# Loading the two operands of the down stage on their own, and preparing down weights one piece at a time

## The chip, the cores and the metric

The kernel runs on one core of a Trainium2 chip. The metric is the time of one execution in device microseconds, the median of three runs. TensorE (PE) multiplies matrices, ScalarE (ACT), VectorE (DVE) and GpSimd (POOL) do elementwise work, and SyncE (SP) issues most of the transfers; ScalarE issues the stores of the output.

## The reference

A conditioned normalisation is followed by a quantised feed-forward network, with a residual at the end. The batch has 16 sequences of 512 tokens of width 512; the inner width is 1536. Only the feed-forward part matters here:

```python
def _L0_ffn_ref(x, w_gate, w_up, w_down):
    x = act_qdq(x)                                  # 16 bit, one scale per tensor
    up = act_qdq(x @ lpbq_dequant(w_up).T)          # weights: 4 bit, a scale per block of 32
    gate = act_qdq(x @ lpbq_dequant(w_gate).T)
    sig = fixed_qdq_u16(jax.nn.sigmoid(gate))
    gate = act_qdq(gate * sig)
    o = act_qdq(gate * up)
    return o @ lpbq_dequant(w_down).T
x = x + _L0_ffn_ref(_L0_cond_ref(x, ...), ...)
```

Each `act_qdq` needs the largest value of a whole tensor before it can quantise anything. That is why the kernel runs in stages and keeps results in DRAM between them.

## The kernel before

There are four stages: the normalisation (0 to 230 us of the profile), the gate product (230 to 715), the up product with the gate's sigmoid (715 to 1222) and the down product (1222 to 1808). Every engine has a program written out by hand, in order, with semaphores between the engines. An instruction that waits holds up everything behind it on its engine. A wait on SP holds up all later transfers of SP.

**Gate stage.** 24 steps n (`NSG`), three for each pair of batches (`part = n % 3`). The products of a pair use a seven-product (Strassen) scheme: `product(n, k)` are 12 matmuls, and DVE sums the results into the quadrants with `c11`, `c12`, `c21`, `c22` (L1205, two instructions each) in a buffer from which SP stores them with `store_gate(n, u)` (L463). In steps 12 to 23 the same engines also prepare the up and down weights in items t, listed in `items_at`. Items 8 to 19 are the twelve pieces of the down weights. For one piece, SP loads weights (L401) and scales (L404) in `load_item(t)`, DVE quantises them in `w_quant_u(t)` (L1085, L1087), POOL makes four combinations (L634 to L639), ACT rounds to f16 (L712), POOL computes the remainder (L644), and SP stores the piece to `wdn_scr` in `spill_unit` (L410). There are two buffers for pieces, so `load_item(t + 2)` first waits for piece t, stores the piece that shares its buffer, waits until the store has landed, and only then issues its loads. Before the change steps 18 to 23 take two pieces each, both between DVE's `c11(n)` and `c22(n)`.

**Down stage.** There are 48 chunks n of 128x2048 (`NCH`), six for each pair i of batches; chunks 6i to 6i+5 belong to pair i. For each chunk SP loads the gate product (`gin2`, int16, 0.5 MB) and the up result (`pin2`, f32, 1 MB). ACT quantises the up result in `quant_up(n)` (L918) into one of three buffers `uq`, DVE multiplies it with the gate product in `quant_o(n)` (L1486), ACT takes the upper half in `upper_o(n)` (two instructions, L951 and L953), DVE the lower half in `lower_o(n)` (L1491). For chunks 0 to 2 DVE does the last three by itself (`whole_o`, L1500 to L1513). DVE builds the operands of the other products in `combine_o(i, n, c)` (L1534). TensorE runs, for each pair from 1 on, product 4 of the pair before and then products 1, 7, 2, 6, 5 and 3; each has 36 matmuls (L1815 to L1817) in three parts c. Products 1, 6 and 5 share one bank, and `carry_out(i, 0..2)` on ACT (L966) copies it out after each of them; product 5 waits for the carry of product 6 (`carry_out(i, 1)`). POOL adds the carries to the residual x (`pad`, L677), `result` on DVE (L1543) makes the output quadrants c11, c22, c12, c21, and `store_out` on ACT's queue (L937) stores them. The buffers `xr` hold x on its way in and the results on their way out; `load_x` (L572) fills them.

The order on ACT in pair i from 1 on, with n0 = 6i + 6: `quant_up(n0+1)`, `quant_up(n0+2)`, stores of c12 and c21 of the pair before, `upper_o(n0)`, `carry_out(i, 0)`, `upper_o(n0+1)`, `quant_up(n0+3)`, `upper_o(n0+2)`, `quant_up(n0+4)`, `quant_up(n0+5)`, store of c11, `carry_out(i, 1)`, `upper_o(n0+3)`, `upper_o(n0+4)`, `carry_out(i, 2)`, `upper_o(n0+5)`, store of c22, `quant_up(n0+6)`.

In the kernel before, both loads of a chunk wait for the product of the chunk two before:

```python
for n in range(2, NCH):
    sp.wait_ge(e_oq, n - 1)          # quant_o(n-2) is done
    load_gu(n, n % 2, e_in)          # both operands, one semaphore
```

Of the kernel before, what the change touches and what calls it, by code (L numbers as in the profile page):

```python
# [6 lines left out]
ALU = mybir.AluOpType  # L7
# [3 lines left out]
P = 128  # L11
# [30 lines left out]
NQ = 2 * B  # L42
XR = 7
MARGIN = -36000.0


def adaln_ffn(nc, x, xT, ids, wd_dn, wu_dn, upb, cols, wnat, wtr, out):
# [9 lines left out]
    with ExitStack() as ctx:  # L57
# [108 lines left out]
        def m_slot(n, cols_, dt):  # L166
# [29 lines left out]
        prod = m_slot(4, CH, F32)  # L196
        uq.append(carve(wgf, 20480, CH, I16))
        o_mem = [carve(hmem, 24576 + n * 8192, 2 * CH, F16) for n in range(5)] + \
                [carve(wgf, n * 8192, 2 * CH, F16) for n in range(2)] + \
# [68 lines left out]
        om_ok, oma_ok = sem("om_ok"), sem("oma_ok")  # L268
        e_in, e_uq, e_oq, e_hi, e_split, e_first = pair("e_in"), sem("e_uq"), sem("e_oq"), sem("e_hi"), sem("e_split"), sem("e_first")
        e_up, d_t, d_copy, d_add, d_out = sem("e_up"), sem("d_t"), sem("d_copy"), sem("d_add"), sem("d_out")  # L270
# [10 lines left out]
        items_at = {12 + 3 * n + c: t for n in range(2) for c, t in enumerate(((4 * n,), (4 * n + 1, 4 * n + 2), (4 * n + 3,)))}  # L281
        items_at.update({18 + n: (NUH + 2 * n, NUH + 2 * n + 1) for n in range(6)})

# [55 lines left out]
        def _(sp):  # L339
# [46 lines left out]
            def load_item(t):  # L386

                p = t % 2
                if t >= 2:
                    sp.wait_ge(prep_lo, NG + t - 1)  # L390
                if t >= NUH + 2:
                    spill_unit(t - 2 - NUH)
                    sp.wait_ge(wdn_out, 32 * (t - 1 - NUH))
                if t < NUH:
                    s, cs, (w, r, s_) = t // 2, slice(t % 2 * HS, (t % 2 + 1) * HS), prep[p][:3]
                    sp.dma_start(w, wtr[s][:, cs]).then_inc(prep_in[p], 16)
                else:
                    s, cs, r, s_ = NSL + (t - NUH) // 3, slice((t - NUH) % 3 * UC, ((t - NUH) % 3 + 1) * UC), unit_r[p], unit_s[p]
                    for n in range(4):
                        at = cs.start + n * P  # L400
                        sp.dma_start(mat(p, 2 * n), wtr[s][:, at:at + P]).then_inc(prep_in[p], 16)  # L401
                for dst, rows in ((r, r_rows), (s_, s_rows)):
                    for q in range(4):
                        sp.dma_start(dst[32 * q:32 * q + 32, :],  # L404
                                     rows[s, q, cs].partition_broadcast(BLK)).then_inc(prep_in[p], 16)
# [60 lines left out]
            for n in range(NSG - 1):  # L466
                if n > 0:
                    store_gate(n - 1, 1)
                if n == 4:
                    sp.wait_ge(hqa_ok, len(quant_act))  # L470
                    load_blocks(1, 1)
                if n in (6, 7):
                    load_blocks(1, 2, ((0,), (1, 2))[n - 6])
                if n == 11:
                    spill_scales()
                    load_item(0)
                    load_item(1)
                for t in items_at.get(n - 1, ()):
                    load_item(t + 2)
                if n > 0:  # L480
                    store_gate(n - 1, 0)
            store_gate(NSG - 2, 1)
            for t in items_at[NSG - 2]:
                load_item(t + 2)
# [43 lines left out]
            with sp.Fori(0, B // 2 - 1) as i:  # L528
                for m in range(6):
                    up_chunk(6 * i + m, m, 3 * i + m // 2, False)  # L530
            def load_gu(n, p, done):
                sp.dma_start(gin2[p], g_scr[n]).then_inc(done[p], 16)
                sp.dma_start(pin2[p], up_scr[n]).then_inc(done[p], 16)

# [4 lines left out]
            sp.wait_ge(gq_ok, NCH)  # L539
            load_gu(0, 0, e_in)  # L540
            sp.wait_ge(gg_ok, NCH)
# [15 lines left out]
            for q in range(2):  # L557
                for dst, scr in ((p_top, up_scr), (g_top, g_scr)):
                    sp.dma_start(dst[:, halves[q]], scr[bass.ds(at, 1), :, halves[q]].rearrange("a p n -> p (a n)")).then_inc(top_in[q], 16)
            load_gu(1, 1, e_in)  # L560
            sp.wait_ge(flag2_ok, 1)
# [12 lines left out]
            for n in range(2, NCH):  # L574
                sp.wait_ge(e_oq, n - 1)
                load_gu(n, n % 2, e_in)
                i, r = n // 6, n % 6
                if n == 2:
                    load_x(0, "c11")
                    load_x(0, "c21")  # L580
                if n == 4:
                    load_x(0, "c22")
                    load_x(0, "c12")
                if i > 0 and r == 2:
                    load_x(i, "c11")
                    load_x(i, "c22")
                if i > 0 and r == 3:
                    load_x(i, "c12")
                if i > 0 and r == 5:
                    load_x(i, "c21")  # L590
            for n in range(XR):
# [95 lines left out]
        def _(act):  # L687
# [124 lines left out]
            for n in range(NSG):  # L812
                i, part = n // NG, n % NG
                if n == 0:
                    quant_h(1)
                first_copy(n)
                if n == 0:
                    upper_m(0, 6)
                    upper_m(0, 5)
                    quant_h(3)  # L820
                elif part == 0:
                    upper_m(i, 7)
                    upper_m(i, 3)
                elif part == 2 and n < NSG - 1:
                    upper_m(i + 1, 1)
                elif part == 2:
                    act.wait_ge(p_done[1], 2 * NSG)
                    upper_h(0, 0)
# [16 lines left out]
                if n < 4:  # L845
                    for j in ((7, 15), (12, 4), (8, 9), (10, 11))[n]:
                        quant_h(j)
                for t in items_at.get(n, ()):
                    w_upper_u(t)
# [64 lines left out]
            def quant_up(n):  # L914

                act.wait_ge(e_in[n % 2], 32 * (n // 2) + 32)
                wait(act, e_split, n - 2)
                nc.scalar.activation(uq[n % 3], pin2[n % 2], ACT.Identity, scale=k("cu")).then_inc(e_uq, 1)  # L918
# [105 lines left out]
        def _(dve):  # L1024
# [51 lines left out]
            def w_quant_u(t):  # L1076

                p = t % 2
                dve.wait_ge(prep_in[p], 144 * min(t // 2 + 1, NUH // 2) + 192 * max(t // 2 + 1 - NUH // 2, 0))
                if t < NUH:  # L1080
# [192 lines left out]
            for n in range(NSG):  # L1273
# [39 lines left out]
                if n == 10:  # L1313
                    scales_second(1, 1, 2)
                for t in items_at.get(n, ()):
                    w_quant_u(t)
                c22(n)
                if n == 0:
                    lower_m(0, 4)
# [163 lines left out]
            def quant_o(n):  # L1483

                dve.wait_ge(e_uq, n + 1)
                V.scalar_tensor_tensor(uq[n % 3], gin2[n % 2], k("cO"), uq[n % 3], ALU.mult, ALU.mult).then_inc(e_oq, 1)  # L1486

# [6 lines left out]
            def whole_o(n, parts):  # L1494

                dve.wait_ge(e_uq, n + 1)
                for v in parts:
                    q, hi, lo = uq[n % 3][:, v], o_both(n)[:, 0, v], o_both(n)[:, 1, v]
                    at_end = v.stop == CH
                    quant = V.scalar_tensor_tensor(q, gin2[n % 2][:, v], k("cO"), q, ALU.mult, ALU.mult)  # L1500
                    if at_end:
# [394 lines left out]
```

## Time and profile before

| | us |
|---|---|
| median of three runs | 1805.3 (1804.91 to 1805.36) |
| profiled execution, its own time | 1810.05 |
| its span, from the first to the last instruction | 1808.2 |
| TensorE busy | 1637.7 (91%) |
| VectorE busy | 1371.4 (76%) |
| ScalarE busy | 1002.2 (55%) |
| GpSimd busy | 194.0 (11%) |
| mean granted TensorE clock | 0.955 of full speed |

The profile is one execution. Busy time is an average over stages with different limits, so the stage in question has to be read by itself.

### The profile page before, as it was taken

The numbers are of one execution on the slowest core, as the hardware profiler recorded it, in microseconds if no ns is written. First come the engines' busy times: TensorE is split into PE (matmuls) and PEld (weight loads), VectorE is DVE, ScalarE is ACT, GpSimd is POOL, SyncE is SP. The second block draws the span as 40 slices with busy tenths as digits, with TensorE's granted clock in tenths as the row PEclk, the third lists the DMA queues.
The fourth block names the chain that finished last, engine by engine and source line by source line (L and its number), as shares of the span: only waits on it lengthen the run. The fifth ranks groups of instructions, "written<-read, shape, count | busy, mean of one in ns | idle before, by whom it ended". The sixth has DMA issues, their size and how long they took to land.

```text
span 1808.2 us, 19929 instructions
## 1 busy us (share of the span) xinstructions
PE 1637.7 (91%) x7212; PEld 735.4 (41%) x7212; DVE 1371.4 (76%) x1510; ACT 1002.2 (55%) x794; POOL 194.0 (11%) x145
## 2 busy tenths in 40 slices
PE   8998999999999777999999999997466977977989
PEld 3444444444444332444444444443122433433434
DVE  4976787997999565888888888886676786776762
ACT  2574665332333222878788778772566556557540
POOL 1142000000112223000000000000011111111121
PEclk9999999999999988999999999999788989988999
DMA  9654214444565446877777777887456446546521
GB/s 355 223 186 158 82 47 155 171 180 151 176 198 187 171 163 214 316 252 256 254 245 257 260 245 255 299 287 258 180 178 248 182 175 256 192 175 261 194 87 47
DMA packets 112430, 369.63 MB, mean 204 GB/s; under 512 B 13218, under 2 KB 22994, under 8 KB 92898
## 3 DMA queue, kind: packets, MB, share of 16 engines
q1 hardware_dynamic: 103634, 351.87, 55.5%
q10 hardware_dynamic: 8720, 16.78, 2.5%
q8 instruction: 43, 0.70, 0.2%
q14 instruction: 33, 0.27, 0.0%
HBM read 220.08 MB, written 148.53 MB: 204 GB/s over the span
## 4 chain that ended last, share of the span: by engine, by line
PE 64%; DVE 14%; DMA 8%; ACT 5%; issue 5%; SPq 4%; POOL 1%; ACTq 0%; DVEq 0%; POOLq 0%
PE psum L1719 9%; PE psum L1720 9%; PE psum L1721 9%; PE psum L1763 6%; PE psum L1764 6%; PE psum L1765 6%; DMA hmem<-up_scr 5%; PE psum L1815 4%; PE psum L1816 4%; PE psum L1817 4%; PE psum L1640 3%; DVE wgs L1486 3%; DVE hmem L1534 2%; PE psum L1627 2%; DMA wdn_scr<-hmem 2%
## 5 line engine op out<-in xcount | busy, mean ns | idle before, releaser
L1815 PE MATMUL psum<-hmem 128*128 128x512 f16 x612 | 241.0, 394 | 109.1 <-ACT hmem L966 67.7
L1763 PE MATMUL psum<-hmem,wgs 128*128 128x512 f16 x672 | 259.2, 386 | 37.1 <-DVE gpos L1205 23.3
L1719 PE MATMUL psum<-hmem 128*128 128x512 f16 x768 | 291.1, 379 | 0.0
L1720 PE MATMUL psum<-hmem 128*128 128x512 f16 x768 | 291.1, 379 | 0.0
L1721 PE MATMUL psum<-hmem 128*128 128x512 f16 x768 | 291.1, 379 | 0.0
L1764 PE MATMUL psum<-hmem,wgs 128*128 128x512 f16 x672 | 258.9, 385 | 0.0
L1765 PE MATMUL psum<-hmem,wgs 128*128 128x512 f16 x672 | 258.3, 384 | 0.0
L1816 PE MATMUL psum<-hmem 128*128 128x512 f16 x612 | 240.5, 393 | 0.0
L1817 PE MATMUL psum<-hmem 128*128 128x512 f16 x612 | 239.6, 392 | 0.0
L918 ACT ACTIVATE wgs<-hmem,K 128x2048 int16<-128x2048 f32 x48 | 95.5, 1999 | 190.0 <-DMA hmem<-up_scr 180.1
L1394 DVE TENSOR_REDUCE umax<-hmem 128x2048 f32 (+1 forms) x47 | 107.4, 2286 | 62.0 <-ACT wgs L885 56.2
L1205 DVE CUSTOM_DVE_ANT_0 hmem<-psum,hmem 128x512 f32<-128x512 f32 x192 | 126.8, 686 | 32.6 <-PE psum L1765 31.1
L1815 PEld LDWEIGHTS psum<-hmem 128*128 128x128 f16 x612 | 61.5, 101 | 192.3 <-issue 100.7
L758 ACT ACTIVATE hmem<-psum 128x2048 f32<-128x2048 f32 x47 | 88.2, 1877 | 90.5 <-PE psum L1721 90.5
L1491 DVE SCALAR_TENSOR_TENSOR hmem<-wgs,hmem 128x2048 f16<-128x2048 int16 x35 | 84.2, 2407 | 57.7 <-ACT hmem L953 57.4
L1763 PEld LDWEIGHTS psum<-hmem,wgs 128*128 128x128 f16 x672 | 66.5, 99 | 123.0 <-issue 33.0
L1227 DVE TENSOR_REDUCE gabs<-hmem 128x1 f32<-128x1024 f32 x96 | 112.6, 1214 | 3.3
L1486 DVE SCALAR_TENSOR_TENSOR wgs<-wgs,K 128x2048 int16<-128x2048 int16 x45 | 104.9, 2343 | 10.1 <-ACT wgs L918 10.1
L1719 PEld LDWEIGHTS psum<-hmem 128*128 128x128 f16 x768 | 75.1, 98 | 90.7 <-issue 0.2
L1721 PEld LDWEIGHTS psum<-hmem 128*128 128x128 f16 x768 | 75.1, 98 | 90.6
L1720 PEld LDWEIGHTS psum<-hmem 128*128 128x128 f16 x768 | 75.1, 98 | 90.6
L1534 DVE TENSOR_TENSOR hmem<-hmem 128x2048 f16<-128x2048 f16 x71 | 97.1, 1398 | 19.5 <-PE psum L1817 19.4
(184 smaller groups left out, 2535.1 us busy)
## 6 DMA issues: line engine op xcount, KB each, us to landing
gate_scr<-hmem SPq DMA_DIRECT2D x48, 1024.0 KB, 4.6
hmem<-gate_scr SPq DMA_DIRECT2D x48, 1024.0 KB, 7.7
hmem<-up_scr SPq DMA_DIRECT2D x48, 1024.0 KB, 6.3
up_scr<-hmem SPq DMA_DIRECT2D x47, 1024.0 KB, 4.8
wgs<-g_scr SPq DMA_DIRECT2D x48, 512.0 KB, 4.0
hmem<-xT_in SPq DMA_DIRECT2D x16, 1024.0 KB, 5.5
hmem<-x_in SPq DMA_DIRECT2D x16, 1024.0 KB, 6.4
hmem<-xT_in SPq DMA_DIRECT2D x32, 512.0 KB, 7.0
```

The costliest lines, as they stand in the source:

```text
L1205: V.tensor_tensor_reduce(view[:, at * S:(at + 1) * S], bank[:, g, :], view[:, copy_at * S:(copy_at + 1) * S], 1.0, 0.0, ALU.add, ALU.max, ...
L1486: V.scalar_tensor_tensor(uq[n % 3], gin2[n % 2], k("cO"), uq[n % 3], ALU.mult, ALU.mult).then_inc(e_oq, 1)
L1534: V.tensor_tensor(dst, a, b, op).then_inc(d_t, 1)
L1719: T.matmul(half[m % 2][:, o, :], hi, ah, start=(kt == 0), stop=False)
L1720: T.matmul(half[m % 2][:, o, :], hi, al, start=False, stop=False)
L1721: last = T.matmul(half[m % 2][:, o, :], lo, ah, start=False, stop=(kt == HK - 1))
L1763: T.matmul(bank[:, g, :], hi, mh, start=first, stop=False, skip_group_check=chained)
L1764: T.matmul(bank[:, g, :], hi, ml, start=False, stop=False, skip_group_check=chained)
L1765: last = T.matmul(bank[:, g, :], lo, mh, start=False, stop=(kt == 1), skip_group_check=chained)
L1815: T.matmul(bank[:, g, :], hi, mh, start=first, stop=False, skip_group_check=chained)
L1816: T.matmul(bank[:, g, :], hi, ml, start=False, stop=False, skip_group_check=chained)
L1817: last = T.matmul(bank[:, g, :], lo, mh, start=False, stop=end, skip_group_check=chained)
```

## The change

In the down stage the two loads of a chunk get a semaphore each and are issued on their own. The up result is loaded once `quant_up(n-2)` has read the buffer; the gate product gets a third buffer and is loaded once `quant_o(n-3)` is done. `quant_up` waits for the up result alone, `quant_o` and `whole_o` also for the gate product. The third buffer takes the place of one of the seven `xr`, and the loads of x move to other chunks: in pair 0 one chunk later, c12 from r = 3 to r = 5, c21 to the first chunk of the next pair.

In the gate stage the pieces of the down weights begin in step 17 and are taken one by one: of the two items of a step the first stays where it was (`early_items`), the second (`late_items`) goes behind `c22(n)` on DVE, behind `first_copy(n+1)` on ACT and behind the second `store_gate` on SP. Step 23 has one item. The four loads of a piece's weights become one transfer.

```diff
-XR = 7
+XR = 6
...
+        gin2.append(carve(hmem, M0 + 16384 + XR * 4096, CH, I16))
...
-        items_at.update({18 + n: (NUH + 2 * n, NUH + 2 * n + 1) for n in range(6)})
+        items_at[17] = (NUH - 1, NUH)
+        items_at.update({18 + n: (NUH + 2 * n + 1, NUH + 2 * n + 2) for n in range(5)})
+        items_at[NSG - 1] = (NUH + NU - 1,)
+
+        def early_items(n):
+            return items_at.get(n, ())[:1]
+
+        def late_items(n):
+            return items_at.get(n, ())[1:]
...
-                    for n in range(4):
-                        at = cs.start + n * P
-                        sp.dma_start(mat(p, 2 * n), wtr[s][:, at:at + P]).then_inc(prep_in[p], 16)
+                    sp.dma_start(blocks_of(mats[p])[:, 0:7:2, :], blocks_of(wtr[s][:, cs])).then_inc(prep_in[p], 16)
...
-                for t in items_at.get(n - 1, ()):
+                for t in early_items(n - 1):
                     load_item(t + 2)
                 if n > 0:
                     store_gate(n - 1, 0)
+                for t in late_items(n - 1):
+                    load_item(t + 2)
             store_gate(NSG - 2, 1)
-            for t in items_at[NSG - 2]:
+            for t in early_items(NSG - 2):
                 load_item(t + 2)
...
-            def load_gu(n, p, done):
-                sp.dma_start(gin2[p], g_scr[n]).then_inc(done[p], 16)
-                sp.dma_start(pin2[p], up_scr[n]).then_inc(done[p], 16)
+            def load_up(n):
+                sp.dma_start(pin2[n % 2], up_scr[n]).then_inc(e_pin[n % 2], 16)
+
+            def load_gate_product(n):
+                sp.dma_start(gin2[n % 3], g_scr[n]).then_inc(e_in[n % 3], 16)
...
             for n in range(2, NCH):
-                sp.wait_ge(e_oq, n - 1)
-                load_gu(n, n % 2, e_in)
+                sp.wait_ge(e_uq, n - 1)
+                load_up(n)
+                wait(sp, e_oq, n - 2)
+                load_gate_product(n)
                 i, r = n // 6, n % 6
-                if n == 2:
+                if n == 3:
                     load_x(0, "c11")
                     load_x(0, "c21")
-                if n == 4:
+                if n == 5:
                     load_x(0, "c22")
                     load_x(0, "c12")
                 if i > 0 and r == 2:
                     load_x(i, "c11")
                     load_x(i, "c22")
-                if i > 0 and r == 3:
+                if i > 0 and r == 5:
                     load_x(i, "c12")
-                if i > 0 and r == 5:
-                    load_x(i, "c21")
+                if i > 1 and r == 0:
+                    load_x(i - 1, "c21")
+            load_x(B // 2 - 1, "c21")
...
                 first_copy(n)
+                for t in late_items(n - 1):
+                    w_upper_u(t)
...
-                for t in items_at.get(n, ()):
+                for t in early_items(n):
                     w_upper_u(t)
...
-                act.wait_ge(e_in[n % 2], 32 * (n // 2) + 32)
+                act.wait_ge(e_pin[n % 2], 16 * (n // 2) + 16)
                 wait(act, e_split, n - 2)
...
-                for t in items_at.get(n, ()):
+                for t in early_items(n):
                     w_quant_u(t)
                 c22(n)
+                for t in late_items(n):
+                    w_quant_u(t)
...
             def quant_o(n):
 
+                dve.wait_ge(e_in[n % 3], 16 * (n // 3) + 16)
                 dve.wait_ge(e_uq, n + 1)
-                V.scalar_tensor_tensor(uq[n % 3], gin2[n % 2], k("cO"), uq[n % 3], ALU.mult, ALU.mult).then_inc(e_oq, 1)
+                V.scalar_tensor_tensor(uq[n % 3], gin2[n % 3], k("cO"), uq[n % 3], ALU.mult, ALU.mult).then_inc(e_oq, 1)
```

## Rows read from the trace of the kernel before

**Rows 1.** Windows by stage: stretch, length, busy us and instructions per engine, clock, DMA

```profile
745.00:1215.00 470.00, 470.00 (x2179) 213.09 (x2178) 390.57 (x290) 376.42 (x198) 0.00 (x0) 1.00 0.78 263
...
1465.00:1531.00 66.00, 56.70 (x255) 25.19 (x254) 48.74 (x28) 39.34 (x25) 10.65 (x5) 0.94 0.56 210
```

**Rows 2.** Waits, whole span: engine and line, releaser, us in total, times, longest

```profile
ACT wgs L918 <- DMA hmem<-up_scr: 180.1, 30, 17.5
...
PE psum L1815 <- ACT hmem L966: 67.7, 7, 13.1
```

**Rows 3.** Chain that ended last, pair 3 (1492 to 1528 us): start, us, what

```profile
1492.55 5.74 DMA hmem<-up_scr
...
1500.22 2.00 ACT wgs L951
...
1515.46 2.27 DVE wgs L1486
...
1518.12 6.89 DMA hmem<-up_scr
...
1526.94 0.68 ACT hmem L966
...
1527.76 0.58 PE psum L1815
```

**Rows 4.** Windows of 2 us, TensorE alone: busy, clock, DMA share, GB/s

```profile
1506.00:1508.00 2.00, 2.00 (x11) 1.00 1.04 438
...
1528.00:1530.00 2.00, 2.00 (x6) 0.50 0.54 132
```

**Rows 5.** Timeline of pair 3 on ACT's queue, DVE and SP's queue

```profile
1476.79 0.38 ACTq L937 DMA_DIRECT2D out<-hmem  x1
...
1497.84 1.23 DVE L1534 TENSOR_TENSOR hmem<-hmem 128x2048 f16<-128x2048 f16 x1 [3.42 <-PE psum L1817]
1504.28 2.29 DVE L1491 SCALAR_TENSOR_TENSOR wgs<-wgs 128x2048 f16<-128x2048 int16 x1 [5.21 <-ACT wgs L953]
1506.48 4.51 DVE L1534 TENSOR_TENSOR hmem<-hmem 128x2048 f16<-128x2048 f16 x2
...
1518.84 2.27 DVE L1491 SCALAR_TENSOR_TENSOR hmem<-wgs,hmem 128x2048 f16<-128x2048 int16 x1
...
1493.03 9.24 SPq L572 DMA_DIRECT2D hmem<-xT_in  x2
```

**Rows 6.** DMA issues, 1400 to 1740 us: count, KB each, median us to landing

```profile
out<-hmem ACTq DMA_DIRECT2D x20, 512.0 KB, 3.3
```

**Rows 7.** Chain that ended last: product 5 of pairs 0, 1, 6; result c21

```profile
1307.24 0.58 PE psum L1815
...
1354.76 1.20 DVE hmem L1543
...
1395.45 0.59 PE psum L1815
...
1725.33 0.59 PE psum L1815
```

**Rows 8.** Chain that ended last, gate stage, 607 to 714 us

```profile
607.37 0.53 SPq L463
...
608.60 4.24 DMA wdn_scr<-hmem
...
618.96 2.47 DMA wdn_scr<-hmem
...
626.51 1.97 DMA hmem<-s_scr
...
689.62 0.54 SPq L463
...
713.88 0.58 PE psum L1763
```

**Rows 9.** Timeline of SP's queue: the weight issues of one piece

```profile
612.86 1.86 SPq L401 DMA_DIRECT2D hmem<-w_slices  x4
```

More of the change, by code:

```diff
@@ L268, in adaln_ffn @@
         om_ok, oma_ok = sem("om_ok"), sem("oma_ok")
-        e_in, e_uq, e_oq, e_hi, e_split, e_first = pair("e_in"), sem("e_uq"), sem("e_oq"), sem("e_hi"), sem("e_split"), sem("e_first")
+        e_in, e_pin = [sem("e_in%d" % n) for n in range(3)], pair("e_pin")
+        e_uq, e_oq, e_hi, e_split, e_first = sem("e_uq"), sem("e_oq"), sem("e_hi"), sem("e_split"), sem("e_first")
         e_up, d_t, d_copy, d_add, d_out = sem("e_up"), sem("d_t"), sem("d_copy"), sem("d_add"), sem("d_out")
@@ L539, in _ @@
             sp.wait_ge(gq_ok, NCH)
-            load_gu(0, 0, e_in)
+            load_gate_product(0)
+            load_up(0)
             sp.wait_ge(gg_ok, NCH)
@@ L559, in _ @@
                     sp.dma_start(dst[:, halves[q]], scr[bass.ds(at, 1), :, halves[q]].rearrange("a p n -> p (a n)")).then_inc(top_in[q], 16)
-            load_gu(1, 1, e_in)
+            load_gate_product(1)
+            load_up(1)
             sp.wait_ge(flag2_ok, 1)
@@ L1078, in w_quant_u @@
                 p = t % 2
-                dve.wait_ge(prep_in[p], 144 * min(t // 2 + 1, NUH // 2) + 192 * max(t // 2 + 1 - NUH // 2, 0))
+                dve.wait_ge(prep_in[p], 144 * (t // 2) + 144)
                 if t < NUH:
@@ L1494, in whole_o @@
             def whole_o(n, parts):
+                dve.wait_ge(e_in[n % 3], 16)
                 dve.wait_ge(e_uq, n + 1)
@@ L1499, in whole_o @@
                     at_end = v.stop == CH
-                    quant = V.scalar_tensor_tensor(q, gin2[n % 2][:, v], k("cO"), q, ALU.mult, ALU.mult)
+                    quant = V.scalar_tensor_tensor(q, gin2[n % 3][:, v], k("cO"), q, ALU.mult, ALU.mult)
                     if at_end:
```

## The prediction, made before the changed kernel was run

> **What bounds the kernel now.** I read the table of stretches first [rows 1]. In the up stage (745 to 1215 us) TensorE is busy all the time: 2179 matmuls in 470.00 us, 0.2157 us each, and nothing else can shorten it. In the down stage one pair of batches takes about 66 us, while its 252 matmuls (7 products of 36) need 252 × 0.2157 = 54.4 us at the full clock. So some 11 us of each pair are lost.
>
> The waits say where [rows 2]: ScalarE stands 180.1 us in 30 waits for loads of the up result, and TensorE stands 67.7 us in seven waits, one in each of the pairs 0 to 6, for ScalarE's carry copies (L966). The chain of pair 3 shows the path [rows 3]. The load of chunk 26 is issued at 1492.55, because `load_gu(26)` waits for `quant_o(24)`; it lands at 1498.3, and only then do `quant_up(26)` and, behind it in ScalarE's order, `upper_o(24)` run (1500.22), though chunk 24 was quantised at 1492.1. Later `quant_o(27)` (1515.46) releases the load of chunk 29 (1518.12, landed 1525.0); `quant_up(29)` stands in ScalarE's queue ahead of `carry_out(3, 1)`, which starts at 1526.94 and releases product 5 at 1527.76. Product 6 had ended near 1518.5, a gap of 9.3 us. After it the granted clock is 0.50, that is 1.2 instead of 2.4 GHz, with 6 matmuls in 2 us instead of 11 [rows 4]; some 3 to 5.5 us of it cost 1.6 to 2.8 us more. 9.3 + 2 is the 11 us.
>
> In the gate stage the chain from 607 to 714 us runs through SP's queue [rows 8]: spill, landing, loads, landing, DVE, and again.
>
> **Down stage, step by step, for pair 3, with the times of before as the frame.** I take product 7's start (1495.2, one c, 2.6 us, before the combine at 1497.84 [rows 5]) as fixed and move what hangs on loads. The order of ScalarE, DVE and TensorE is unchanged.
>
> 1. The up load of chunk n now waits for `quant_up(n-2)`, not for `quant_o(n-2)`. New ahead of chunk 25's load on SP is `load_x` of c21, which waits for the store of c22 (issued 1476.79 [rows 5]; some 2 us later in a 54.4 us period, as its carry then runs right behind the product). A store lands 3.3 us after its issue [rows 6], an up load some 6 us after its own [rows 3]: c22 stored 1478.7, landed about 1482.5, chunk 25 at 1489. Chunk 26 follows with 1.5 MB, 3.8 us at the rate of a full burst, about 0.4 MB per us (one slice has 438 GB/s [rows 4]): 1492.7. So `quant_up(26)` starts about 5.6 us before its present 1498.3.
> 2. `upper_o(24)` (two passes of 2.00 us [rows 3]) then ends near 1499.2 and `lower_o(24)` starts there instead of 1504.28 [rows 5]; the combine ahead of it, held by TensorE until 1497.84, ends at 1499.07, so DVE's 5.2 us wait is gone.
> 3. Two combines, 4.51 us together [rows 5] (product 7, which they wait for, is through at 1503.0), end near 1506, `quant_o(26)`, `lower_o(25)`, `quant_o(27)` at about 2.27 each [rows 3] end at 1512.9, the result c11 (1.2) at 1514.1, `lower_o(26)` at 1516.3. It ends at 1521.1 now [rows 5].
> 4. `quant_up(29)` needs its data (its load waits for `quant_up(27)`, about 1507, landed 1513.5) and a free `uq` buffer, that is `lower_o(26)`: 1516.3 to 1518.3. The carry follows at 1518.3, and product 6 ends at 1495.2 + 3 × 7.77 = 1518.5. The gap of 9.3 us becomes about 1 us, and with it goes the half clock.
> 5. SP's other new wait is `load_x` of c22 for the pair after, now for the store of c21 (six `xr` instead of seven). That store is issued right after `quant_up(26)` begins, lands near 1497, and the up load of chunk 27 behind two x loads near 1504; ScalarE needs it after `upper_o(25)`, at 1504.5. Before, SP stood 9.24 us at this place as well [rows 5]. It is hidden by less than 1 us: uncovered, each us there is one us of step 4.
>
> So a pair can run at TensorE's 54.4 us, but steps 2, 4 and 5 each have under 1 us to spare. Bounds: 54.4 us, and 62 us if step 4's end comes no earlier than now (rival A). I take 57, nearer the lower end, since all loads move by more than 5 us and only landings of more than 8 us would undo that.
>
> The Trainium skill (DMA: Bandwidth & Descriptors, § Where 436 GB/s comes from) says that HBM-side traffic is bound by about 358 GB/s per core. The trace has a slice at 438 GB/s [rows 4], which is above that. By the page, as an estimate, step 5's burst of 4 MB would take 11.2 us instead of 9.5 us at 0.42 MB per us; rival D is the time that follows.
>
> **Pairs 0 and 1.** The same walk. Chunks 2 to 5 are loaded when their slots are free, not after `quant_o`. `carry_out(0, 0)`, held by TensorE's first products, ends near 1262.8, `quant_up(5)` at 1264.8, `upper_o(3)` to `(5)`, with 2 us for `quant_o(5)` between, at 1278.7; DVE's combine for product 7's last c at 1282.3, product 7 at 1284.9, product 6 at 1292.7. `quant_up(6)` ends at 1280.7 and frees the slot of chunk 8, which lands at 1286.5, so `quant_up(8)` is through before `carry_out(0, 1)` is due, where it stood ahead of it until 1306.5. Product 5 of pair 0 starts near 1292.7, not 1307.24 [rows 7]: 14.5 us, and with the half clock behind that gap 16. The chain through chunks 9 to 11 keeps this to the result c21 of pair 0 (now 1354.76 to 1355.9 [rows 7]), which releases product 7 of pair 1. Pair 1 loses its own gap, the 13.1 us of [rows 2], and some 1 us of waits ahead of it: product 5 near 1365.5 instead of 1395.45, **30 us**. From there to pair 6's product 5 (1725.33) are five periods, 329.9 us, 66.0 each. At 57: 5 × 9 = **45 us**. The half clock after the last gap: **2.8 us**. Down stage: 78 us.
>
> **Gate stage.** Now a step from one `store_gate(n-1, 1)` to the next takes (689.62 - 607.37) / 3 = 27.4 us [rows 8]. The parts: store and first spill landed +5.5 us; four weight issues 1.86 [rows 9], eight scale issues 3.7; second spill landed, 3.0; issues again 5.6; landing 2.0: +21.1; then DVE 4 us and, in two of three steps, operand preparations of 1.3 or 5 us.
>
> - Weights in one transfer: 1.86 becomes about 0.45, twice: -2.8 us.
> - The second `store_gate` (0.55 us, 1 MB) moves from behind both pieces to between them. Its issue stays in the sum, and the second spill now lands behind a gate store, as the first does: 4.24 instead of 2.47 us, and a slower issue [rows 8]: +2.5 us, bounds 0 to +3. I take the row that has a gate store ahead.
> - c22 now runs before the late piece: -1.3 us. TensorE's product 4 and its followers run under the late piece's load.
> - Four steps with two spills: 4 × about -1.5 = -6 us. Ahead of them, step 17 has a second piece now, in a stretch where TensorE was always busy: +2.
> - The last step has one piece: store at 689.62, spill 5.5, loads 4.2, landing 2.0, DVE 2.7: c22 14.4 us after the store, against 24.3 to 713.88 [rows 8]: -10.
>
> Gate stage: 14 us, bounds 0 and 21 (late spills without contention). The up stage behind it is bound by TensorE throughout, so all of it is kept.
>
> **Sum.** 78 + 14 = 92 us. The profiled execution took 1810.05 us (span 1808.2); the median of the runs is 1805.3, 4.75 below. 1810.05 - 92 = 1718, in the median **1713 us**.
>
> **Rivals.**
>
> - A, another wait takes over in the pairs: `quant_up(29)` is held by `lower_o(26)` (`uq` has three buffers). If DVE's chain stays where it is, it starts at 1521.1 instead of 1525.0 [rows 5]: 4 us of 11 per pair. For it: DVE is busy 48.74 us of 66 [rows 1], and steps 2 and 5 have no slack. Against: `lower_o(24)` ahead of it waits 5.21 us for ScalarE. Period 62: 5 × 4, half of the 30, no clock back: 35 + 14 = 49 us, 1756 us. The ground between (periods 59 to 62, all of the 30 kept) ends at 1723 to 1738.
> - B, the gate stage gives nothing, since SP serves as many bytes and stands behind one more gate store: 1727 us with the down stage as above.
> - C, slower: the six `xr` buffers. Up loads of chunks 25 and 27 stand behind x loads that wait for stores, and those behind `quant_up(26)`: a ring. SP has stood 9.24 us for such stores [rows 5]. If both waits took that instead of 3.5, the pair has 11.5 us more, about 66 as now. Slower than before needs the 30 and the 14 us eaten as well, periods above 66 + 44/5 = 75. The stores stand 3.3 us in the median, against it.
> - D, bursts of loads are slower than I reckon, and the slots of steps 2 and 5 have no cover: 1.7 us more in each of six pairs, 10 us: 1723 us. Against it stands the slice at 438 GB/s [rows 4]. The page named above speaks for it.
>
> **How the numbers follow.** Main case (period below 59): 0.58, the likeliest; 0.15 of it goes with B and 0.05 with D. A and the ground between: 0.31. C or some other ring in mild form, ending between 1765 and 1801: 0.06; within 0.2% (3.6 us, about what the measurement can tell): 0.02; slower: 0.03. The lower end is period 54.4 with 21 us in the gate stage: 13 + 7 below 1713, 1693; the upper end is A with some of the gate stage lost: 1762. Outside I leave about 2 in 10, most of it above. Faster 0.95, same 0.02, slower 0.03.
>
> **What would show it.** TensorE's gap before product 5 (L1815 waiting for L966) about 1 us; periods of 55 to 59 us between those starts; ScalarE's wait for up loads well below 180 us; no granted clock of 0.5 inside pairs 2 to 6. In the gate stage one weight issue, c22 ahead of the second piece, steps of 24 to 28 us, and the up stage beginning 14 us earlier. It is wrong if product 5 still waits for a carry behind `quant_up` (A), if SP's wait at `load_x` grows over 9 us (C), or if the steps stay at 27 us (B).

## The result, and the profile after

The changed kernel takes 1717.7 us in the median (1715.87 to 1720.86) against 1805.3 us: the ratio is 0.9518, 95% interval [0.9495, 0.954]. Run again beside three experiments it gave 0.9522 [0.9505, 0.9539]. The forecast was 1713 us with 1693 to 1762 around it. The profiled execution took 1715.87 us (span 1714.1), where the forecast said 1718.

Line numbers move with the edit: the products of the down stage are now L1838 to L1840 (before L1815 to L1817), the gate products L1786 to L1788, `quant_up` L937, `carry_out` L985, `quant_o` L1508, `lower_o` L1513, the combine L1557, a result L1566, GpSimd's sum ahead of a result L694, `store_gate` L471, the spill L418, the up load L542, the load of the gate product L545, `load_x` L586.

Windows by stage after, as in [rows 1]: the up stage, then one pair of the down stage.

```profile
735.00:1203.00 468.00, 468.00 (x2170) 212.21 (x2169) 390.64 (x291) 376.18 (x198) 0.00 (x0) 1.00 0.78 265
1483.00:1538.00 55.00, 54.66 (x253) 24.51 (x252) 50.60 (x29) 39.09 (x24) 12.51 (x5) 1.00 0.65 248
```

A pair that took 66 us with TensorE busy for 56.7 of it, at a granted clock of 0.94, takes 55 us with TensorE busy for 54.66 at 1.00. The up stage is as it was. The period is exact: product 4 of three pairs in turn starts 55.05 us apart, each behind a wait of 0.16 us.

```profile
1428.25 0.38 PE L1838 MATMUL psum<-hmem 128*128 128x512 f16 x1 [0.16 <-DVE hmem L1566]
...
1483.30 0.38 PE L1838 MATMUL psum<-hmem 128*128 128x512 f16 x1 [0.16 <-DVE hmem L1566]
...
1538.34 0.38 PE L1838 MATMUL psum<-hmem 128*128 128x512 f16 x1 [0.16 <-DVE hmem L1566]
```

The two waits of [rows 2] after: first over the whole span, then TensorE's over the down stage (1240 us to the end).

```profile
ACT wgs L937 <- DMA hmem<-up_scr: 64.3, 21, 6.5
```

```profile
PE psum L1838 <- DVE hmem L1566: 19.2, 7, 15.5
...
PE psum L1838 <- ACT hmem L985: 1.7, 6, 0.8
```

ScalarE waits 64.3 us for up loads where it waited 180.1. TensorE's wait for the carry, 67.7 us in seven gaps, is 1.7 us in six. One long gap is left, 15.5 us ahead of product 7 of pair 1; it was there before, with 15.2 us.

Now the gate stage, by the first and last start of its matmuls in the profiles of the kernel before and of the changed one (duration in ns as minimum, median, maximum; then the first and last start in us).

```profile
L1763 PE MATMUL psum<-hmem,wgs x672: 376/379/634, 235.4 to 717.7; 128*128 128x512 f16 x168
```

```profile
L1786 PE MATMUL psum<-hmem,wgs x672: 376/379/635, 233.7 to 706.1; 128*128 128x512 f16 x168
```

It takes 472.4 us in place of 482.3, 9.9 us less. It also starts 1.7 us earlier, though the stage ahead of it is the same code: over the fourteen profiles of this study that start lies anywhere from 229.6 to 237.1 us. So lengths of a stage are compared below, not moments. GpSimd's all-reduce, which opens the down stage, starts at 1222.34 us before and at 1210.45 after, 11.9 us earlier. The rest of the 94.2 us between the two profiled executions, 82 us, is the down stage.

### The profile page after: what moved, and what is told of

It is laid out like the page before. It is cut to its first block, busy times and chain, and to the rows that moved or that the text cites. A ratio compares the mean times of both kernels' runs of the same rounds, so it can differ in the third digit from the quotient of the medians.

```text
span 1714.1 us, 19940 instructions
## 1 busy us (share of the span) xinstructions
PE 1625.3 (95%) x7212; PEld 733.1 (43%) x7212; DVE 1383.1 (81%) x1510; ACT 1002.0 (58%) x794; POOL 211.6 (12%) x145
## 4 chain that ended last, share of the span: by engine, by line
PE 71%; DVE 12%; ACT 4%; issue 4%; DMA 4%; SPq 3%; POOL 1%; DVEq 0%; ACTq 0%; POOLq 0%
PE psum L1742 9%; PE psum L1743 9%; PE psum L1744 9%; PE psum L1838 6%; PE psum L1786 6%; PE psum L1787 6%; PE psum L1788 6%; PE psum L1839 6%; PE psum L1840 6%; PE psum L1663 3%; SPq L412 2%; PE psum L1650 2%; DVE wgs L1508 2%; DMA wdn_scr<-hmem 2%; POOL hmem L694 1%
## 5 line engine op out<-in xcount | busy, mean ns | idle before, releaser
L1786 PE MATMUL psum<-hmem,wgs 128*128 128x512 f16 x672 | 258.0, 384 | 29.3 <-DVE hmem L1285 14.9
L1838 PE MATMUL psum<-hmem 128*128 128x512 f16 x612 | 236.9, 387 | 36.0 <-DVE hmem L1566 19.2
L1788 PE MATMUL psum<-hmem,wgs 128*128 128x512 f16 x672 | 257.5, 383 | 0.0
L1840 PE MATMUL psum<-hmem 128*128 128x512 f16 x612 | 236.1, 386 | 0.0
L937 ACT ACTIVATE wgs<-hmem,K 128x2048 int16<-128x2048 f32 x48 | 95.7, 1998 | 92.6 <-DMA hmem<-up_scr 64.3
L1786 PEld LDWEIGHTS psum<-hmem,wgs 128*128 128x128 f16 x672 | 66.4, 99 | 115.8 <-DVE hmem L1285 17.8
L1838 PEld LDWEIGHTS psum<-hmem 128*128 128x128 f16 x612 | 60.7, 99 | 117.9 <-issue 31.2
L1557 DVE TENSOR_TENSOR hmem<-hmem 128x2048 f16<-128x2048 f16 x71 | 97.3, 1397 | 14.1 <-PE psum L1840 14.1
L694 POOL TENSOR_TENSOR hmem<-hmem,wgs 128x1024 f32<-128x1024 f32 x24 | 76.0, 3177 | 233.7 <-ACT wgs L985 233.7
L1788 PEld LDWEIGHTS psum<-hmem,wgs 128*128 128x128 f16 x672 | 66.4, 99 | 81.4 <-issue 3.7
```

The lines of the kernel that those rows point to most:

```text
L1786: T.matmul(bank[:, g, :], hi, mh, start=first, stop=False, skip_group_check=chained)
L1788: last = T.matmul(bank[:, g, :], lo, mh, start=False, stop=(kt == 1), skip_group_check=chained)
L1838: T.matmul(bank[:, g, :], hi, mh, start=first, stop=False, skip_group_check=chained)
L1840: last = T.matmul(bank[:, g, :], lo, mh, start=False, stop=end, skip_group_check=chained)
```

## The experiments

Ratios are to the kernel before, run on the same chip. Edits are against the changed kernel unless another is named; they are shortened, with lines left out at `...` and mostly without what a line adds to its semaphore.

**The two parts alone.** The first undoes the gate part: weights in four transfers, both pieces at the start of a step.

```
-  items_at[17] = (NUH - 1, NUH)
-  items_at.update({18 + n: (NUH + 2*n + 1, NUH + 2*n + 2) for n in range(5)})
...
+  items_at.update({18 + n: (NUH + 2*n, NUH + 2*n + 1) for n in range(6)})
...
-  sp.dma_start(blocks_of(mats[p])[:, 0:7:2, :], blocks_of(wtr[s][:, cs]))
+  for n in range(4): sp.dma_start(mat(p, 2*n), wtr[s][:, at:at + P])
```

> Only the down part of the change: up results loaded on their own, a third gate-product buffer, six x buffers; the gate stage as before. Read from the two traces, the down stage gained 82 us and the gate stage 12. If the two parts are independent, the time is near 1805 - 82 = 1723 us (1719 to 1729). If the down gain leaned on the earlier end of the gate stage, or the gate stage gained nothing of its own, it is another: 1718 or less if the gate part is worth nothing, above 1735 if the parts help each other.

Measured 1728.09 us, 0.9565 [0.9547, 0.9584]. The second undoes the down part: up result and gate product loaded together behind `quant_o`, two buffers of each, seven `xr`, the loads of x at their old chunks.

```
-  XR = 6
+  XR = 7
...
-  sp.wait_ge(e_uq, n - 1)
-  load_up(n)
-  wait(sp, e_oq, n - 2)
-  load_gate_product(n)
+  sp.wait_ge(e_oq, n - 1)
+  load_gu(n, n % 2, e_in)
...
```

> Only the gate part of the change: weights of a piece in one transfer, pieces one by one; the down stage as before. Theory: about 12 us, since the all-reduce behind the up stage came 11.9 us earlier in the changed kernel: 1793 us (1789 to 1797). My prediction had 14 us: 1791. Rival (the gate part gives nothing): 1805.

Measured 1792.79 us, 0.9931 [0.9907, 0.9956]. 4.35% and 0.69% make 5.04%, where the whole change has 4.8%: within the intervals the parts add. The gate part is worth 12 us, the down part 79.

**What carries the down part.** One kernel keeps the early up load and goes back to two buffers of the gate product, so that the gate load of chunk n waits for `quant_o(n-2)` again.

```
-  XR = 6
+  XR = 7
...
-  sp.dma_start(gin2[n % 3], g_scr[n]).then_inc(e_in[n % 3], 16)
+  sp.dma_start(gin2[n % 2], g_scr[n]).then_inc(e_in[n % 2], 16)
...
-  wait(sp, e_oq, n - 2)
+  wait(sp, e_oq, n - 1)
...
```

> The changed kernel, but the gate product has two buffers as before, so the gate load of chunk n waits for quant_o(n-2); up loads still go on their own; the freed memory is a seventh x buffer again. Theory (the gain of the down stage is the early up load): gate 28 then goes out after quant_o(26), up load 29 behind it lands about when lower_o(26) ends, and a pair takes 55 to 58 us: 1716 to 1735 us. Rival (the third buffer carries the gain, since an up load stands on the queue behind a gate load that waits): a pair takes over 60 us, 1745 us or more.

Measured 1717.9 us, 0.9505 [0.9488, 0.9522]: the same as the whole change. The period is the same too:

```profile
1484.98 0.38 PE L1837 MATMUL psum<-hmem 128*128 128x512 f16 x1 [0.16 <-DVE hmem L1565]
...
1540.03 0.38 PE L1837 MATMUL psum<-hmem 128*128 128x512 f16 x1 [0.16 <-DVE hmem L1565]
```

SP does wait for those buffers. These are waits between 1420 and 1700 us, first two of SP (L544 is the load of the gate product, L541 that of the up result), then ScalarE's for up loads:

```profile
SPq L544 <- DVE wgs L1507: 148.2, 23, 11.8
...
SPq L541 <- ACT wgs L936: 33.9, 7, 7.9
```

```profile
ACT wgs L936 <- DMA hmem<-up_scr: 15.3, 8, 3.0
```

148 us of waiting on the queue cost nothing: ScalarE waits no more for the up loads behind them than in the changed kernel, which has 37.1 us in the same window. The other kernel does the reverse: three buffers, but the up load waits for `quant_o` as before.

```
-  sp.wait_ge(e_uq, n - 1)
+  sp.wait_ge(e_oq, n - 1)
   load_up(n)
-  wait(sp, e_oq, n - 2)
   load_gate_product(n)
```

> The changed kernel with its three gate-product buffers and six x buffers, but the up load of chunk n waits for quant_o(n-2) as before, instead of quant_up(n-2). Theory (what held product 5 was the late up load): the pairs go back to 64 to 66 us and the gain of the gate stage stays: 1780 to 1795 us. Rival (the gate load alone made the landing late, and 512 KB less ahead of each up load is enough): below 1740 us.

Measured 1778.72 us, 0.984 [0.9815, 0.9865], just under what was expected. Its chain near 1500 us is that of [rows 3] again, and TensorE's mean clock over such a pair is 0.93:

```profile
1492.65 2.35 DVE wgs L1507
1495.02 6.82 DMA hmem<-up_scr
1501.86 0.38 ACT wgs L936
...
1503.77 0.68 ACT hmem L984
1504.58 0.58 PE psum L1837
```

`quant_o` releases the up load, its landing releases `quant_up`, which stands ahead of the carry, which releases product 5. Product 5 starts at 1439.50, 1504.58, 1568.39, 1631.50 and 1695.31: 63.9 us a pair, against 66.0 before. ScalarE stands 167.7 us for up loads, nearly the 180.1 of before. The 2 us a pair do not come from the third buffer: here a gate load waits for `quant_o(n-2)`, as it would with two. What is left for them is the up load's place ahead of the gate load, a semaphore for each and the moved loads of x, which no run takes apart. Between this run and the one with two buffers, on the same chip, lie 61 us (1778.72 and 1717.9). So the early up load is what gained most: 61 us of the down part's 79.

**What carries the gate part.** The two edits were taken apart. Here the weights go in four transfers, with the pieces one by one.

```
-  sp.dma_start(blocks_of(mats[p])[:, 0:7:2, :], blocks_of(wtr[s][:, cs]))
+  for n in range(4): sp.dma_start(mat(p, 2*n), wtr[s][:, at:at + P])
```

> The changed kernel, with the weights of a piece in four transfers again. Theory (SP's queue is on the chain of the gate stage, issue by issue): an issue of four takes 1.86 us and that of one 0.38, so each piece costs 1.5 us more; with about ten pieces on the chain that is 12 to 15 us over the changed kernel: 1729 to 1733 us. Rival (the landing sets the step and the issues lie beside it): within 4 us of the changed kernel, 1714 to 1722.

Measured 1733.23 us, 0.9568 [0.9544, 0.9592]. And here they go in one transfer, with both pieces at the start of a step.

```
...
-  items_at.update({18 + n: (NUH + 2*n + 1, NUH + 2*n + 2) for n in range(5)})
...
+  items_at.update({18 + n: (NUH + 2*n, NUH + 2*n + 1) for n in range(6)})
   def early_items(n):
-      return items_at.get(n, ())[:1]
+      return items_at.get(n, ())
   def late_items(n):
-      return items_at.get(n, ())[1:]
+      return ()
```

> The changed kernel, with both pieces of a step handled at its start again, the weights still in one transfer. Theory (my prediction's terms): one transfer alone gives 2.8 us in each of some four steps, which is most of what the gate stage gained, and the one-by-one order gives little in a step and some us at the end: 1718 to 1724 us. Rival (the order one by one carries the gain): 1726 to 1730.

Measured 1713.04 us, 0.9469 [0.9442, 0.9496]: below both bounds that I had given, and below the whole change. The four profiles make a table. The first column is the kernel with the down part alone; the gate stage of the kernel before is its twin, with 482.3.

| gate stage, us | weights in four | weights in one |
|---|---|---|
| both pieces at the start | 481.2 | 469.9 |
| one by one | 487.0 | 472.4 |

One transfer gives 11 to 15 us. The order one by one takes 2.5 to 6 us back. Part of it is seen in the landings of the spills. First the changed kernel, two pieces of one step, then the kernel with both pieces at the start (chain of work; start, us, what).

```profile
611.96 0.54 SPq L471
...
613.20 4.83 DMA wdn_scr<-hmem
...
622.33 0.55 SPq L471
...
623.57 4.32 DMA wdn_scr<-hmem
```

```profile
600.24 4.24 DMA wdn_scr<-hmem
...
609.41 2.47 DMA wdn_scr<-hmem
```

One by one, each spill stands behind a gate store of 1 MB (L471), and the second lands after 4.32 us in place of 2.47. No run moves that store alone. To be sure that the lower time was not the earlier start of that profile (229.6 us), the order was tried again beside the changed kernel, with two buffers of the gate product as well (the two diffs above, that of the order and that of the buffers, together).

> The changed kernel itself, as the measure for the three runs beside it: 1716 to 1721 us. Its gate stage, from the first to the last of TensorE's gate matmuls, should take 472 us, as in the four profiles with this gate stage so far (471.4 to 472.4).

Measured 1716.41 us, 0.9522 [0.9505, 0.9539], gate stage 472.1.

> The changed kernel with two things of the kernel before: both pieces of a step at its start, and two gate-product buffers with seven x buffers. Theory (neither of the two edits gives anything; one by one costs 2 to 3 us in the gate stage): the gate stage takes 470 us, and the time is 2 to 5 us below the changed kernel's of the same chip. Rival (the 1713 us of the run with the pieces two by two came from a shorter first stage alone): the same as the changed kernel within 1 us.

Measured 1712.29 us, 0.9483 [0.9462, 0.9503], gate stage 468.0 (it started late, at 237.1). The two intervals just miss each other: about 4 us for the order, as two buffers of the gate product changed nothing above.

**What the chain of a piece is made of.** Eight of its issues are scales. The first try puts each kind of scale in one transfer.

```
   for dst, rows in ((r, r_rows), (s_, s_rows)):
-      for q in range(4):
-          sp.dma_start(dst[32*q:32*q + 32, :], rows[s, q, cs].partition_broadcast(BLK))
+      sp.dma_start(dst, rows[s, :, cs].unsqueeze(1).to_broadcast([4, BLK, cs.stop - cs.start]))
```

> The changed kernel, with the eight scale transfers of a piece in two (prep_in counts 48 in place of 144 for a piece). Theory (SP's issues are on the chain of the gate stage): six issues of 0.46 us less in each piece, 2.8 us, over about ten pieces 25 us, bounded below by TensorE's 18.1 us for a step against 25: 1690 to 1705 us. Rival (the descriptors of a merged transfer take as long, or spill and landing set the step): 1712 to 1720.

Measured 1767.68 us, 0.9759 [0.9736, 0.9781], with a gate stage of 521.4 us, 49 more than in the whole change, which neither theory had. The issues did fall. What grew is the landing (chain; L409 issues the weights, L411 the scales):

```profile
634.68 0.38 SPq L409
635.11 0.52 SPq L411
635.68 7.01 DMA hmem<-s_scr
642.72 0.70 DVE hmem L1102
```

The window inside that landing shows why (columns as in [rows 1], the last three are clock, DMA share and GB/s):

```profile
639.00:641.00 2.00, 2.00 (x11) 0.92 (x10) 0.00 (x0) 0.00 (x0) 0.00 (x0) 1.00 0.26 102
```

A share of 0.26 of 16 engines is four engines, moving 102 GB/s, for 512 KB of scales. The merged access pattern has four quarters as its outermost dimension. The Trainium skill (DMA: Bandwidth & Descriptors, § Rules for kernel authors) says that an outermost dimension smaller than 16 keeps a transfer to at most that many DMA engines; the trace agrees, with 0.26 where the rule gives 4/16. The next spill, behind these transfers on the queue, landed after 10.11 us.

So the scales were merged the other way: the two kinds lie in one array in DRAM, and a quarter of both goes in one transfer, over 32 partitions as before.

```
...
-  for dst, rows in ((r, r_rows), (s_, s_rows)):
       for q in range(4):
-          sp.dma_start(dst[32*q:32*q + 32, :], rows[s, q, cs].partition_broadcast(BLK))
+          sp.dma_start(dst[32*q:32*q + 32], rs_rows[:, s, q, cs].unsqueeze(0).to_broadcast([BLK, 2, size]))
```

> The changed kernel with both kinds of scales of a quarter in one transfer: four transfers of 128 KB for a piece in place of eight of 64 KB, each over 32 partitions, as now. Theory (the issues on SP's queue are on the chain, and the merged transfers were slow because their outermost dimension of four left them to about four of the DMA engines): four issues of 0.46 us less a piece, 1.85 us, over ten pieces some 15 to 19 us: 1699 to 1705 us. Rival (a merged transfer's data come later by what its issue saves): within 4 us of the changed kernel, or slower.

Measured 1709.54 us, 0.9478 [0.9461, 0.9495], gate stage 466.4: faster than the whole change, but by 6 to 8 us, not by 15 to 19. Much of what the issues saved, some 1.8 us a piece, went into landings, as these rows of DMA issues show, between 560 and 700 us (KB each, median us to landing; in the changed kernel the `s_scr` and `r_scr` transfers of 64 KB have 2.1 and 2.5 between 600 and 690, and the spills 4.3):

```profile
hmem<-rs_scr SPq DMA_DIRECT2D x44, 128.0 KB, 3.4
wdn_scr<-hmem SPq DMA_DIRECT2D x20, 224.0 KB, 4.8
```

With both pieces at the start of a step on top of it (the diff of the order above):

> The same, with both pieces of a step at its start again. Theory: the 15 to 19 us of the scales and 2 to 3 us of the order add up: 1695 to 1703 us. Rival (with shorter steps the early piece is hidden in the changed kernel's order, and the order gives its gain there): slower than the run with the pieces one by one.

Measured 1708.97 us, 0.9473 [0.9459, 0.9487], gate stage 463.9, 2.5 us under the one before. In the median the two can't be told apart.

The last kernel takes this one and issues the weights of a piece behind its spill, ahead of the wait for the spill's landing; the weights' buffer is not what the spill reads.

```
   spill_unit(t - 2 - NUH)
-  sp.wait_ge(wdn_out, 32 * (t - 1 - NUH))
   sp.dma_start(blocks_of(mats[p])[:, 0:7:2, :], blocks_of(wtr[s][:, cs]))
+  sp.wait_ge(wdn_out, 32 * (t - 1 - NUH))
   for q in range(4):
       sp.dma_start(dst[32*q:32*q + 32], rs_rows[:, s, q, cs].unsqueeze(0).to_broadcast([BLK, 2, size]))
```

> The run with merged pairs of scales and both pieces at the start of a step, and the weights of a piece now issued behind its spill, ahead of the wait for the spill's landing (they go to memory that the spill does not read). Theory (the chain of a piece is spill, landing, issues, landing): the weight issue of 0.38 us leaves the chain, and the scales no longer stand behind the 256 KB of weights on the queue: 0.4 to 1.0 us in each of ten pieces, 4 to 10 us: gate stage 454 to 460 us in place of 463.9, ratio to the kernel before 0.942 to 0.945. Rival (the weights' packets delay the spill's landing by as much): gate stage within 2 us of 463.9.

Measured 1700.33 us (1697.79 to 1702.79), 0.9405 [0.9393, 0.9418], the fastest of all. Its gate stage:

```profile
L1784 PE MATMUL psum<-hmem,wgs x672: 376/379/634, 234.8 to 692.5; 128*128 128x512 f16 x168
```

457.7 us, 6.2 less than without this edit. The scales land after 2.8 us in place of 3.4, now that the weights go out well ahead of them:

```profile
hmem<-rs_scr SPq DMA_DIRECT2D x44, 128.0 KB, 2.8
```

The rival does not hold: the spills land after 4.4 us, where they took 4.3. The ratio lies a little below the 0.942 to 0.945 expected. Against the run without this edit it fell by 0.0068, some 12 us, of which the gate stage shows 6.2. The two were run on different chips, and the other 6 us are not explained.

## Why the prediction was right, and where a step failed

**Steps 1 to 4 of the pair** held to about half a microsecond. The rows show ScalarE and DVE in pair 4, which after the change runs when pair 3 ran before. As the period is exact, its chunks 30 to 35 stand for the chunks 24 to 29 of the forecast. The combine that waits for product 7 starts at 1501.69 here and at 1497.84 in the frame of before [rows 5], so 3.85 us are taken off to compare.

```profile
1495.92 2.00 ACT L937 ACTIVATE wgs<-hmem,K 128x2048 int16<-128x2048 f32 x1 [1.77 <-DMA hmem<-up_scr]
...
1507.77 2.00 ACT L937 ACTIVATE wgs<-hmem,K 128x2048 int16<-128x2048 f32 x1 [0.79 <-DMA hmem<-up_scr]
1511.93 2.00 ACT L970 ACTIVATE wgs<-wgs,K 128x2048 f16<-128x2048 int16 x1 [2.16 <-DVE wgs L1508]
...
1519.76 2.00 ACT L937 ACTIVATE wgs<-hmem,K 128x2048 int16<-128x2048 f32 x1 [1.91 <-DVE wgs L1513]
...
1521.67 1.36 ACT L985 ACTIVATE hmem<-psum,K 128x512 f32<-128x512 f32 x2
```

```profile
1501.69 1.22 DVE L1557 TENSOR_TENSOR hmem<-hmem,wgs 128x2048 f16<-128x2048 f16 x1 [1.68 <-PE psum L1840]
1502.84 2.28 DVE L1513 SCALAR_TENSOR_TENSOR hmem<-wgs,hmem 128x2048 f16<-128x2048 int16 x1
...
1517.39 2.27 DVE L1513 SCALAR_TENSOR_TENSOR wgs<-wgs 128x2048 f16<-128x2048 int16 x1
```

Less 3.85, with the forecast for the chunk six lower in brackets: `quant_up(32)` 1492.1 (1492.7), `lower_o(30)` 1499.0 (1499.2), the end of `lower_o(32)` 1515.8 (1516.3), `quant_up(35)` 1515.9 to 1517.9 (1516.3 to 1518.3), the carry 1517.8 (1518.3). The wait of rival A is there, 1.91 us for `lower_o(32)`, but it ends before product 6 does; product 5 then waits 0.18 us for the carry, in place of 9.3.

**Step 5** came out at its edge: `quant_up(33)` (27 in the forecast) waited 0.79 us for its load, where I had given it under 1 us of slack. It cost nothing, because ScalarE waits 2.16 us for `quant_o(32)` right behind it. The forecast sign for rival C, a wait of SP at `load_x` above 9 us, was a poor one. It was 9.8 at its longest before, in 12 waits, and has grown to 18.1, and the pair runs at 55 us all the same (SP's waits over the down stage):

```profile
SPq L586 <- DMA out<-hmem: 247.3, 25, 18.1
```

**The period.** I took 57 us out of the ground between 54.4 and 62; it was 55.0. From product 5 of pair 1 to that of pair 6 are 274.9 us, a gain of 55 and not 45: this term of the sum was sized 10 us too low, since the delays for which I had stayed above TensorE's minimum were nearly all hidden. What is left of a pair over TensorE's 54.4 us are two short waits: that of product 5 for the carry, and that of product 4 for the result c22, 0.16 us in the rows of the result. At each, two matmuls start some 0.55 us apart in place of 0.22. Here is the first, and the chain that leads to the second:

```profile
1522.48 0.38 PE L1838 MATMUL psum<-hmem 128*128 128x512 f16 x1 [0.18 <-ACT hmem L985]
```

```profile
1523.56 4.45 DVE wgs L1508
1528.12 2.01 ACT hmem L970
...
1532.63 0.69 ACT wgs L985
1533.45 3.44 POOL hmem L694
1536.91 1.29 DVE hmem L1566
```

**Pairs 0 and 1.** All is counted from the all-reduce that opens the stage. Product 5 of pair 0 came 16.2 us earlier (14.5 forecast, 16 with the clock). Of these, 13.6 reached product 7 of pair 1; 2.6 us were given back on the way, where `quant_o(7)` and `lower_o(7)` took 4.4 us each while GpSimd worked beside them. Product 5 of pair 1 came 25.9 us earlier instead of 30. After the last gap 1.4 us were gained, not 2.8. The sum is 25.9 + 55.0 + 1.4 = 82 us, forecast 78.

**The gate stage** is where a step failed: 9.9 us, not 14. The stores `store_gate(n-1, 1)` of the steps 17, 18 and 22 part it; these are the rows before and after (the third before is in [rows 8]).

```profile
564.74 0.54 SPq L463 DMA_DIRECT2D gate_scr<-hmem  x1
...
581.25 0.54 SPq L463 DMA_DIRECT2D gate_scr<-hmem  x1
```

```profile
565.04 0.55 SPq L471 DMA_DIRECT2D gate_scr<-hmem  x1
...
586.79 0.54 SPq L471 DMA_DIRECT2D gate_scr<-hmem  x1
...
690.40 0.54 SPq L471 DMA_DIRECT2D gate_scr<-hmem  x1
```

With the first and last matmul of the stage (233.7 and 706.1, before 235.4 and 717.7) the parts are these. The last column is the kernel of the experiments with one transfer for the weights, both pieces at the start and two buffers of the gate product; its stores start at 566.43, 582.95 and 680.46, its matmuls run from 237.1 to 705.1.

| part of the gate stage | forecast, us | measured, us | both pieces at the start |
|---|---|---|---|
| up to the store of step 17 | 0 | 331.3 - 329.3 = +2.0 | 329.3 |
| step 17, "+2" | +2 | 21.8 - 16.5 = +5.2 | 16.5 |
| four steps, "4 × about -1.5" | -6 | 103.6 - 108.4 = -4.8 | 97.5 |
| last step, "-10" | -10 | 15.7 - 28.1 = -12.4 | 24.6 |

The -2.8 us for the weights in one transfer was near: with both pieces at the start it gives 2.6 us in each of the four steps (97.5 us, and 108.0 with four transfers and the down part alone), over the stage 11 to 15 us. The step that failed is "step 17 has a second piece now, in a stretch where TensorE was always busy: +2": that piece brings a spill with its landing into the step, and costs 5.2 us. The steps ahead of it, for which I counted nothing, lose 2 us to the same order, as the last column shows; steps 13 and 16 hold two items as well, and their second goes late too. In the four steps the order costs 1.5 us each, where the forecast had +2.5 and -1.3. The last step, with one piece, gives 8.9 us of this back. In all the order is a loss of 2.5 to 6 us. The forecast's parts of a step of before add up to 21.7 us, not to the 21.1 that it writes and [rows 8] shows; no term was taken from that sum.

**The rivals.** A's wait exists and is hidden but for the 0.18 us; B (nothing from the gate stage) falls with 12 us for the gate part alone; C's waits exist and are hidden, and with seven `xr` and two buffers of the gate product the time is the same; D needed 1.7 us a pair, of which the 0.65 us over TensorE's minimum leave no room.

That the two errors, +4 us in the down stage and -4 us in the gate stage, cancel is luck; so is part of the first, which is 10 us too little for the pairs less 5.5 us too much ahead of them and behind. The median is 4.7 us above the forecast for another reason: I took the median as 4.75 us below the profiled execution, as it was before, and this time it is 1.8 us above.

## What to carry to other kernels

Ask of each load which buffer it needs, and let it wait for that alone: a load tied to the release of its neighbour's buffer can hold an engine's whole queue, and here freeing it was worth some 61 us while a third buffer was worth nothing. On a queue whose issues are on the chain, count issues and landings together: four transfers in one gave 11 to 15 us, eight in four gave 6 to 8 where their issues alone promised 15 to 19, eight in two cost 50. And a small edit that rides along with a good one should be timed alone: the order one by one lost 2.5 to 6 us under a gain of 87.

## What was not expected of the hardware

Two transfers of 256 KB whose outermost dimension was four ran on about four DMA engines: share 0.26, 102 GB/s, 7.0 us from the last issue to landing, where eight transfers of 64 KB over 32 partitions landed some 2 us behind their last issue.

Instructions of GpSimd and VectorE that run at the same time take longer here. `quant_o` takes 2.34 us and took 4.45 us beside GpSimd's sum (L694) at 1523.56; that sum takes 2.34 us at its shortest, 3.44 us at 1533.45 beside `lower_o`, and up to 4.5. The Trainium skill (GPSIMD Engine Reference, § 1. Specifications) says that GpSimd shares its way to SBUF with VectorE and contends with its instructions that read two inputs there. Both `quant_o` and `lower_o` are such. Who pays differs: beside the `lower_o` at 1502.84, which kept its 2.28 us, the sum took 4.14. No run here took that overlap away, so its part in the wait for c22 that a pair still has, and in the 2.6 us of pair 1, is read from the trace and not shown.
